# Far routes sent from the rows in SBUF straight to their 64 partitions

## The edit

The rows are no longer written to DRAM. Each route transfer reads the expert's row, 2 KB in one partition of SBUF, 64 times with a step of zero, and writes it to 64 partitions. The number of route transfers, their order, their queue and their destinations stay as they were.

```diff
-        rows_out = per_batch("rows_out")
...
             def rows(b):
                 sp.wait_ge(comb_rows_ready[b], 1)
-                sp.dma_start(row(route_rows, b), row(comb_rows, b)).then_inc(rows_out[b], 16)
-                sp.wait_ge(rows_out[b], 16)
 
             def routes_of(b, pair, s, ready):
 
                 for j in range(2):
                     expert = 2 * (pair - 1) + j
                     sp.dma_start(slot(s)[j * INTER:(j + 1) * INTER, :],
-                                 route_rows[expert:expert + 1, b * SEQ:(b + 1) * SEQ].broadcast_to([INTER, SEQ])
+                                 row(comb_rows, b)[expert:expert + 1, :].unsqueeze(1).broadcast_to([1, INTER, SEQ])
                                  ).then_inc(ready, 16)
```

## What the kernel has to compute

```python
x = x + attention(layernorm(x), ctx)                 # (2, 512, 128)
xf = layernorm(x)
scores = sigmoid(xf @ gate_weight.T)                 # token x 32
# best 4 of 8 groups by scores + bias, then the best 6 experts in them
tw = scores[topk]; tw = tw / tw.sum(-1) * 2.5
combine = zeros(T, 32); combine[t, topk] += tw       # weight of each expert for each token
for e in range(32):
    g, u = xf @ gu[e][:64].T, xf @ gu[e][64:].T
    routed += combine[:, e, None] * (silu(g) * u @ down[e].T)
out = x + routed + shared_expert(xf)
```

## The kernel as it stood

| | |
|---|---|
| time, median of 2 runs | 137.38 us (137.31 to 137.45) |
| the profiled execution | 137.8 us, span 136.0 us |
| PE busy | 117.1 us (86%) |
| DVE busy | 94.7 us (70%) |
| POOL busy | 83.7 us (62%) |
| ACT busy | 73.8 us (54%) |
| hardware DMA queue q1 | 12.03 MB, 25.7% of 16 engines |
| routes from DRAM | 54 transfers of 128 KB, median 3.0 us to landing |
| rows to DRAM | 2 transfers of 64 KB, median 1.6 us to landing |

### One profiled run, no edit

One profiled execution on the slowest core, in us unless ns is written; L12 is line 12 of the kernel. 1 busy time (PEld: TensorE's weight loads), 2 busy tenths in 40 slices (PEclk: granted clock), 3 DMA queues, 4 the chain that ended last, 5 costly groups with the idle time before them and its releaser, 6 DMA issues. The chain is left out here.

```text
span 136.0 us, 1755 instructions
## 1 busy us (share of the span) xinstructions
PE 117.1 (86%) x517; PEld 85.7 (63%) x517; DVE 94.7 (70%) x214; ACT 73.8 (54%) x138; POOL 83.7 (62%) x90
## 2 busy tenths in 40 slices
PE   5689998998899702999999999976999899999980
PEld 2365687877669502875676857745877587877740
DVE  0682999883149999326957849999528987969910
ACT  4146857376995430845483993632736656465601
POOL 6669789952259970358554327851644977786530
PEclk9999999999999995599999999999999999999999
DMA  3999100000000000016666000000046665630002
GB/s 130 260 406 432 73 0 0 0 7 0 0 0 2 7 0 0 0 43 194 212 199 209 10 0 0 7 0 0 19 177 205 203 210 207 206 111 0 0 0 77
DMA packets 6009, 12.27 MB, mean 90 GB/s; under 512 B 1072, under 2 KB 1328, under 8 KB 5872
## 3 DMA queue, kind: packets, MB, share of 16 engines
q1 hardware_dynamic: 5856, 12.03, 25.7%
q10 hardware_dynamic: 144, 0.13, 0.3%
HBM read 11.50 MB, written 0.66 MB: 89 GB/s over the span
## 5 line engine op out<-in xcount | busy, mean ns | idle before, releaser
L508 POOL TENSOR_TENSOR q_lo<-h,q_hi 128x512 fp32r<-128x512 f32 x30 | 41.4, 1386 | 24.8 <-ACT q_hi L636 24.7
L619 ACT ACTIVATE act_g<-bank 128x512 f32<-128x512 f32 x34 | 20.2, 596 | 28.3 <-PE bank L1002 24.9
L916 DVE TENSOR_TENSOR h<-routes,raw_w 128x512 f32<-128x512 f32 x27 | 28.4, 1065 | 7.2 <-DVE raw_w L896 3.6
L998 PE MATMUL bank<-yn_hi,w_hi 128*128 128x512 f32 x68 | 29.2, 429 | 0.3 <-ACT act_g L619 0.3
L999 PE MATMUL bank<-yn_hi,w_lo 128*128 128x512 f32 x68 | 27.4, 402 | 0.0
L1002 PE MATMUL bank<-yn_lo,w_hi 128*128 128x512 f32 x68 | 27.2, 400 | 0.0
L896 DVE TENSOR_TENSOR raw_w<-bank,act_g 128x512 f32<-128x512 f32 x27 | 18.4, 683 | 12.1 <-ACT act_g L619 10.3
L487 POOL TENSOR_TENSOR w_lo<-raw_w,w_hi 128x384 fp32r<-128x384 f32 (+1 forms) x17 | 16.9, 1010 | 7.7 <-ACT w_hi L612 7.0
L636 ACT ACTIVATE q_hi<-h 128x512 fp32r<-128x512 f32 x30 | 18.8, 626 | 5.2 <-PE bank L1002 3.2
L998 PEld LDWEIGHTS bank<-yn_hi,w_hi 128*128 128x128 f32 x68 | 13.2, 195 | 4.1 <-issue 1.0
L1002 PEld LDWEIGHTS bank<-yn_lo,w_hi 128*128 128x128 f32 x68 | 13.0, 192 | 3.2
(11 more groups left out here) (139 smaller groups left out, 179.4 us busy)
## 6 DMA issues: line engine op xcount, KB each, us to landing
routes<-route_rows_dram SPq DMA_DIRECT2D x54, 128.0 KB, 3.0
raw_w<-weights_dram SPq DMA_DIRECT2D x2, 576.0 KB, 6.8
raw_w<-weights_dram SPq DMA_DIRECT2D x1, 1152.0 KB, 11.4
raw_w<-weights_dram SPq DMA_DIRECT2D x1, 960.0 KB, 9.1
routes<-x_tok_dram SPq DMA_DIRECT2D x2, 256.0 KB, 3.9
small<-small_dram SPq DMA_DIRECT2D x1, 288.0 KB, 4.8
small<-small_dram SPq DMA_DIRECT2D x1, 257.0 KB, 3.4
out_t_dram<-att_t SPq DMA_DIRECT2D x1, 256.0 KB, 3.6
```

Of the source, the lines that this page charges most:

```text
L508: nc.gpsimd.tensor_tensor(h_lo[i % 2], product_of(n), h_hi[i % 2].bitcast(F32), ALU.subtract).then_inc(h_lo_ready, 1)
L619: nc.scalar.activation(act_g[n % 2][:], gate_bank[n % 2][:], ACT.Silu).then_inc(silu_ready, 1)
L916: nc.vector.tensor_tensor(h[n % H_BUFS][:], route, gu(n), ALU.mult).then_inc(h_ready, 1)
L998: nc.tensor.matmul(out, lhs_t[0], rhs[0], start=start, stop=False)
```

## Forecast, written ahead of the run

The prediction took route transfers from one SBUF partition, one after the other, as the bound: start at 57.9 us, 262 us of transfers to about 320, 8.3 us after the last product and 1.4 us between span and time: 330 us, range 200 to 430.

## On the chip

Run time went up by 110.0%.

The kernel became slower: 286.29 us (median of 11 runs, 285.79 to 290.24) against 137.38 us, a ratio of 2.0997, 95% interval 2.088 to 2.1114. The ratio is taken from fast runs alone: three of ten runs of the kernel before took 140.6 to 140.7 us, and without them the base is lower than 137.38. The profiled execution has a span of 284.4 us.

The account below looks back on a forecast made before the run.

Parts of the forecast that it names:

- The rate goes by how many partitions are touched: Route transfers: with 16 engines at work, the SBUF partitions touched set the rate, so a one-partition source is far narrower.
- one sixteenth of 432: Route transfers from one partition: one sixteenth of the weights' rate, 27 GB/s, or 4.85 us for one transfer.
- 219 GB/s for the routes: Route transfers before the change: SP issues 131,072 bytes each 0.598 us, the same limit as about 210 into 64 partitions.
- 54 of them, one after the other, 262 us: Route transfers in the queue: 54 at 4.85 us each, without overlap, take 262 us in place of 32.
- Start and end: Around the route transfers: they can start at 57.9 us; 8.3 us follow the last product; 1.4 us between span and time.
- The transfers of both batches run without a break: Route queue: batch 1's rows are ready before batch 0's transfers drain, so the queue stays full.
- The other side: Route transfers: one partition reads as fast as DRAM, writes still set 0.6 us; 135.5 us; within 2%: 0.14.
- 1.60 us trip: Before batch 1's first products: the rows' trip to DRAM on the chain of waits, 1.60 us, which the change takes out.

## Looking back

### Why the prediction was right, and where it was off

The prediction was 330 us with a range of 200 to 430; the time is 286.29 us. The direction and the mechanism, a source too narrow for the transfers, were right. One step failed: that the transfers run one after the other.

**The main cause.** Every route transfer now takes its 128 KB from one partition of SBUF, and one partition gives about 27.5 GB/s. Neighbouring partitions share a path out of SBUF in groups of four (read from SP's issue lengths, whose pattern repeats every four transfers, and from the 1.32 us of a transfer from 16 partitions), and while the sources stay in one group a transfer takes 4.77 us, where SP issued one in 0.60 us with the row in DRAM. The products on DVE then waited 168.0 us in all for routes, where it was 3.5. What shows it as the cause: with the same transfers reading 32 partitions, still in SBUF and still without the copy in DRAM, the kernel took 136.53 us; with 16 partitions 150.77 us (both leave out the choice of the expert); with half of the one-partition sources moved to partitions 64 to 95 it took 193.88 us, and moved to partitions 32 to 63, 286.31 us.

**The rate goes by how many partitions are touched.** The prediction read this from the rates before (up to 432 GB/s into 128 partitions, about 210 into 64) and took one sixteenth of 432, 27 GB/s, for a source of one partition, 4.85 us for a transfer. Measured: 4.77 us. The sixteenth came from no row: in proportion to the partitions, as those two rates are, one partition would give 3.4 GB/s and a transfer 39 us. So the size of this term came out right without support from the profile before. A smaller slip: its 219 GB/s for the routes took SP's 0.598 us without the 0.04 us to the next issue; with it the pace is about 205 GB/s, as the rate in the page's slices is. What counts is not the number of partitions alone but which path they lie on: with every second source moved 32 partitions away nothing was gained, with 64 the mean transfer went from 4.08 to 2.35 us, 56 GB/s, which is two paths at once. The Trainium skill (SBUF — State Buffer, "Door 1: The DMA port swizzle") puts partitions 32 apart in one half on one port and gives 27.6 GB/s for partitions 0 to 3. The runs agree with both, with 286.31 us for the copy 32 away and 27.5 GB/s for one partition.

**The step that failed: 54 of them, one after the other, 262 us.** From the first issue (56.60 us) to the last landing (276.95 us) it is 220.4 us, 4.08 for a transfer. The experts are sent in the order of their partitions, so every fourth transfer begins a new group, and there two transfers overlap. The issues show it: of four in a row between 100 and 132 us, two held SP for 4.77 us, and the others for 3.5 to 4.2 and for 1.9 to 2.8. That transfers from different groups do overlap is what the run with every second source 64 partitions away shows (2.35 us each). This term is 42 us too large, nearly all of the miss.

**Start and end.** The start was put at 57.9 us and was 56.6; the stretch from the last product to the end was put at 8.3 us and was 7.3 (277.1 to 284.4); between span and time 1.4 us were put, and it was 1.7 (284.4 and 286.09).

**The transfers of both batches run without a break.** The prediction expected batch 1's rows before batch 0's transfers were through. This held: ACT wrote these rows from 127.6 to 128.1 us, SP issued batch 0's last transfer at 132.5 us, and DMA was busy for 0.87 of the time before 128 us (from 57) and after it (to 277).

**The other side: SBUF as a source is as fast as DRAM, and only the trip of the rows to DRAM and some waiting go, 135.5 us.** It didn't happen, but the run with 32 source partitions prices it: a ratio to the kernel before of 0.9952 (0.9907 to 0.9996), 0.5% where the prediction gave 1.4%. The 1.60 us trip did lie on the chain of waits, and batch 1's first product did start 1.9 us earlier without it, but the split of the second product on ACT then waited for PE's matmuls in place of the routes and came only 0.4 us earlier, and the profiled span was 0.4 us shorter.

### What to carry to other kernels

A transfer that repeated one row over 64 partitions was paced by its narrower side here: a row in one partition of SBUF gave 27.5 GB/s, the same row in DRAM about 205. So a trip through DRAM of 1.6 us can pay for itself on the first transfer (an estimate from 4.77 us against 0.60 and 1.60). If rows must be sent from SBUF, rows that follow each other in the queue belong in partitions that don't share a path out of it, and here two placements were tried: every second source 64 partitions away gave two paths at once (193.88 us in place of 286.29), 32 away nothing (286.31). A wait on the chain is worth no more than what lies before the next wait behind it; 1.6 us on the chain were worth half a per cent of the time here, about 0.7 us (0.1 to 1.3 by the interval).

### What the runs showed of the hardware

The DMA engines were 87% busy at 33 GB/s from 57 to 164 us; before the change they were 58% busy at 195 GB/s from 98 to 121 us, and with 32 source partitions 81% busy at 193 GB/s from 98 to 120 us. So a high busy share alone doesn't tell a loaded engine from one whose source is slow.

Four groups of four partitions read at once gave a little less each: 25 GB/s (1.32 us for a transfer from 16 partitions, one run) against 27.5 for one alone.

TensorE's granted clock was 0.75 of full speed on average from 57 to 164 us after the change and 0.65 from 164 to 277 us, a mixture of 1.2 and 2.4 GHz, where it was 0.99 from 57 to 98 us before. PE now stood waiting in between, 102.9 us of it at line 995 (gate and up) for DVE's product of the two, which in turn came behind products that waited for routes. The mean matmul of that line went from 429 to 552 ns, off the chain that set the end. Only the last six matmuls, behind the last product, lie on that chain: they took 3.5 us at a granted clock of 0.73 (277 to 284.4 us), where they took 1.7 at 1.00.
